# Slot attention: layernorms applied by ScalarE in place of VectorE, with the shift made by GpSimd

**Profile.** How to read it: one execution, slowest core, us unless ns; L and a number is a source line. 1 busy time by engine, 2 the same in 40 slices (tenths; PEclk the granted TensorE clock), 3 DMA queues, 4 the chain that set the end, 5 groups by cost and what they waited for, 6 DMA issues and landing times. The chain is left out here.

```text
span 3301.3 us, 56260 instructions
## 1 busy us (share of the span) xinstructions
PE 2748.2 (83%) x15450; PEld 1230.6 (37%) x15451; DVE 2116.1 (64%) x5279; ACT 1613.9 (49%) x2817; POOL 679.8 (21%) x861
## 2 busy tenths in 40 slices
PE   5457857789889898899889898899889898897688
PEld 3235522233333333333333333333333333333266
DVE  7882356676667676677667676676667676653245
ACT  3222203455555555555555555555555555564234
POOL 3442221212212121212122121212212121210000
PEclk8778957899999999999999999999999999999689
DMA  0003121212122212212122212212121212200000
GB/s 31 0 0 125 61 70 40 62 52 56 30 66 59 65 36 56 66 48 66 37 66 56 55 47 58 66 47 61 38 70 54 53 43 61 66 18 17 20 19 23
DMA packets 82598, 162.00 MB, mean 49 GB/s; under 512 B 28374, under 2 KB 69170, under 8 KB 76754
## 3 DMA queue, kind: packets, MB, share of 16 engines
q1 hardware_dynamic: 81298, 156.49, 17.1%
q0 software_dynamic: 1024, 2.10, 0.2%
HBM read 119.95 MB, written 36.25 MB: 47 GB/s over the span
## 5 line engine op out<-in xcount | busy, mean ns | idle before, releaser
L1198 ACT ACTIVATE tf_probs<-tf_s_ps 128x512 f32<-128x512 f32 x2016 | 1133.8, 597 | 912.9 <-PE tf_s_ps L1109 814.4
L1285 DVE TENSOR_REDUCE tf_neg_maxM<-tf_m_ps 128x1 f32<-128x512 f32 x1536 | 980.4, 678 | 264.1 <-PE tf_m_ps L1081 263.9
L1109 PE MATMUL tf_s_ps<-tf_q_hat,tf_k_hat 76*128 76x512 bf16 x1536 | 608.7, 400 | 122.0 <-DMA tf_q_hat<-tf_max_partsM 101.6
L1081 PE MATMUL tf_m_ps<-tf_k_hat,tf_q_hat 73*128 73x512 bf16 x1536 | 607.5, 404 | 58.2 <-DVE tf_neg_maxM L1285 30.2
L1293 DVE TENSOR_REDUCE tf_neg_maxC<-tf_m_ps 128x3 f32<-128x480 f32 (+2 forms) x552 | 317.4, 612 | 259.4 <-PE tf_m_ps L1092 259.3
L1135 PE MATMUL tf_o_ps<-tf_probs,tf_v_aug 128*9 128x512 f32 x3072 | 406.3, 601 | 0.0
L1081 PEld LDWEIGHTS tf_m_ps<-tf_k_hat,tf_q_hat 73*128 73x128 bf16 x1536 | 153.0, 100 | 571.9 <-DVE tf_neg_maxM L1285 398.3
L1092 PE MATMUL tf_m_ps<-tf_ck_hat,tf_cq_hat 73*128 73x160 bf16 x1536 | 205.6, 244 | 123.9 <-DMA tf_cq_hat<-tf_cq_rows 101.6
L1109 PEld LDWEIGHTS tf_s_ps<-tf_q_hat,tf_k_hat 76*128 76x128 bf16 x1536 | 154.0, 101 | 292.0 <-ACT tf_probs L1198 116.7
L1092 PEld LDWEIGHTS tf_m_ps<-tf_ck_hat,tf_cq_hat 73*128 73x128 bf16 x1536 | 119.2, 101 | 336.5 <-issue 164.5
L848 POOL TENSOR_TENSOR tf_roped<-tf_own,tf_partner 128x512 f32<-128x512 f32 (+1 forms) x96 | 104.2, 1085 | 528.5 <-DVE tf_partner L1268 528.5
(11 more groups left out here) (339 smaller groups left out, 3565.6 us busy)
## 6 DMA issues: line engine op xcount, KB each, us to landing
tf_q_hat<-tf_q_rows SPq DMA_DIRECT2D x24, 1152.0 KB
tf_k_hat<-tf_k_rows SPq DMA_DIRECT2D x72, 384.0 KB
tf_cq_hat<-tf_cq_rows SPq DMA_DIRECT2D x24, 1152.0 KB
tf_q_rows<-tf_parts_q SPq DMA_DIRECT2D x24, 384.0 KB, 2.6
tf_k_rows<-tf_parts_k SPq DMA_DIRECT2D x24, 384.0 KB, 2.6
tf_cq_rows<-tf_parts_cq SPq DMA_DIRECT2D x24, 384.0 KB, 2.5
tf_ck_hat<-tf_ck_rows SPq DMA_DIRECT2D x72, 120.0 KB
moe_w_in<-in_m_in_dram SPq DMA_DIRECT2D x8, 512.0 KB, 6.7
```

The source lines that it names most:

```text
L1081: mm(m_banks[st.bank_of("M", piece)][:, :], q_hat[b][0:ROWS_MAX, head, q * P:(q + 1) * P], k_hat[b][0:ROWS_MAX, head, :], start=True, stop ...
L1109: last = mm(out[:, :], k_hat[b][0:ROWS_ALL, head, kt * P:(kt + 1) * P], q_hat[b][0:ROWS_ALL, head, :], start=True, stop=True)
L1198: nc.scalar.activation(probs[c % PROBS][:, :], s_banks[st.bank_of("S", piece)][:, :], ACT.Exp)\
L1285: nc.vector.tensor_reduce(neg_max["M"][:, piece[2]:piece[2] + 1], m_banks[st.bank_of("M", piece)][:, :], AX.X, ALU.max, negate=True).then_ ...
```

**Old kernel.**

- median of 3 runs: 3312.98 us (3308.83 to 3433.79)
- the profiled execution: 3303.06 us, span 3301.3 us
- busy share of the span: PE 83%, VectorE 64%, ScalarE 49%, GpSimd 21%
- the three rounds of the slot attention: 28.0 to 96.3, 96.3 to 164.5, 164.5 to 236.0 us
- busy in the middle round (68.2 us): PE 36.41, VectorE 56.55, ScalarE 19.63, GpSimd 30.83 us
- granted TensorE clock in the middle round: 0.78 of full

**Reference program.**

```python
x_in = _ln(x, lnkv_g, lnkv_b)                     # x: the context
k = x_in @ wk + bk
v = x_in @ wv + bv
slots = q_mu + jnp.exp(q_logsig) * noise          # noise: layernorm of the main x
for _ in range(3):
    prev = slots
    q = _ln(slots, lnq_g, lnq_b) @ wq + bq
    logits = jnp.einsum('bnd,bkd->bnk', k, q) / scale
    attn = jax.nn.softmax(logits, axis=-1) + EPS_ATTN
    attn = attn / jnp.sum(attn, axis=1, keepdims=True)
    upd = jnp.einsum('bnk,bnd->bkd', attn, v)
    slots = upd @ wu + bu + prev
    h = _ln(slots, lnm_g, lnm_b) @ w1 + b1
    slots = jax.nn.gelu(h, approximate=False) @ w2 + b2 + slots
    slots = _ln(slots + x_cls[:, None, :], lnp_g, lnp_b)
```

**Patch.** In the three rounds ScalarE writes `xh` as rstd * slots + shift, one activation a tile, where VectorE wrote it as (slots - mean) * rstd. GpSimd makes the shift, -mean * rstd, with two more small instructions in each step: one before the two that make rstd and one behind them. ScalarE's order is new: all four batches of the first layernorm stand before its first take of a turned tile, the second layernorm's stand among the takes, and the third's at the end of the round. The layernorms ahead of the rounds stay on VectorE.

```diff
--- before.py
+++ after.py
@@ -108,6 +108,8 @@
         mv = sb("mv", [P, TILES, 2])
         rstd = sb("rstd", [P, TILES])
         minus_half = sb("minus_half", [P, TILES])
+        neg_mean = sb("neg_mean", [P, TILES])
+        shift = sb("shift", [P, TILES])
 
         l_ps = [ps(f"l_ps{i}", [P, SEQ]) for i in range(2)]
         s_ps = [ps(f"s_ps{i}", [P, 2, SEQ]) for i in range(2)]
@@ -133,6 +135,7 @@
             "share_ready", "attn_ready", "mass_ready", "prev_ready", "gain_done")
         out_ready, out_free, round_done, x_added, cls_ready = mem.sems(
             "out_ready", "out_free", "round_done", "x_added", "cls_ready")
+        mean_negated, pow_done = mem.sems("mean_negated", "pow_done")
 
 
 
@@ -212,6 +215,15 @@
                 return nc.gpsimd.tensor_tensor(out[:, c:c + count], out[:, c:c + count], minus_half[:, c:c + count],
                                                ALU.pow)
 
+            def shift_step(c, count, n):
+                nc.gpsimd.tensor_scalar(neg_mean[:, c:c + count], mv[:, c:c + count, 0], -1.0, None, ALU.mult)\
+                    .then_inc(mean_negated, 1)
+                rstd_step(mv, rstd, c, count, n + 2).then_inc(pow_done, 1)
+                pool.wait_ge(mean_negated, n + 1)
+                pool.wait_ge(pow_done, n + 1)
+                nc.gpsimd.tensor_tensor(shift[:, c:c + count], neg_mean[:, c:c + count], rstd[:, c:c + count], ALU.mult)\
+                    .then_inc(rstd_done, 1)
+
             pool.wait_ge(ctx_aggr, 1)
             rstd_step(c_mv, c_rstd, 0, 2 * BATCH, 0).then_inc(c_rstd_done, 1)
             pool.wait_ge(x_aggr, 1)
@@ -224,7 +236,7 @@
                 for b in NB:
                     n = ln_n(r, 0, b)
                     wait_apart(pool, aggr_done, n + 1, passed["pool"])
-                    rstd_step(mv, rstd, b * QT, QT, n + 2).then_inc(rstd_done, 1)
+                    shift_step(b * QT, QT, n)
                 for b in NB:
                     pool.wait_ge(round_done, rb(r, b) + 1)
                     nc.gpsimd.tensor_tensor(tiles(prev, b), tiles(slots, b), over_tiles("bu", QT), ALU.add)\
@@ -365,6 +377,13 @@
                                          scale=col(gain) if gain else 1.0).then_inc(l_free, 1)
 
             with act.Fori(0, ROUNDS) as r:
+                def normalise(kind, b):
+                    act.wait_ge(rstd_done, ln_n(r, kind, b) + 1)
+                    for t in range(b * QT, (b + 1) * QT):
+                        last = nc.scalar.activation(xh[:, t, :], slots[:, t, :], affine, bias=shift[:, t:t + 1],
+                                                    scale=rstd[:, t:t + 1])
+                    last.then_inc(xh_done, 1)
+
                 def exps(b):
                     act.wait_ge(bias_ready, rb(r, b) + 1)
                     for t in range(2):
@@ -373,6 +392,8 @@
                                                     accum_out=total[:, b, t:t + 1])
                     last.then_inc(exp_done, 1)
 
+                for b in NB:
+                    normalise(0, b)
                 take(r, TURN_Q, turned, affine, "q_b", "q_g", NB[0:2])
                 take(r, QUERY, q_t, affine, "bq", None, NB[0:2])
                 exps(0)
@@ -382,9 +403,16 @@
                 take(r, QUERY, q_t, affine, "bq", None, NB[3:4])
                 exps(2)
                 exps(3)
-                for pair in (NB[0:2], NB[2:4]):
-                    take(r, TURN_M, turned, affine, "m_b", "m_g", pair)
-                    take(r, HIDDEN, hid, ACT.Gelu, "b1", None, pair)
+                normalise(1, 0)
+                normalise(1, 1)
+                take(r, TURN_M, turned, affine, "m_b", "m_g", NB[0:2])
+                normalise(1, 2)
+                normalise(1, 3)
+                take(r, HIDDEN, hid, ACT.Gelu, "b1", None, NB[0:2])
+                take(r, TURN_M, turned, affine, "m_b", "m_g", NB[2:4])
+                take(r, HIDDEN, hid, ACT.Gelu, "b1", None, NB[2:4])
+                for b in NB:
+                    normalise(2, b)
 
         @block.vector
         def _(dve):
@@ -431,13 +459,6 @@
                         layernorm_stats(tiles(slots, b), stats[:, t, :], mv[:, t, :], QT, aggr_done, ln_n(r, kind, b) + 3)
                     return run
 
-                def normalise_slots(kind):
-                    def run(b):
-                        t = slice(b * QT, (b + 1) * QT)
-                        dve.wait_ge(rstd_done, ln_n(r, kind, b) + 1)
-                        normalise(tiles(xh, b), tiles(slots, b), mv[:, t, :], rstd[:, t], QT).then_inc(xh_done, 1)
-                    return run
-
                 def maxima(b):
                     dve.wait_ge(s_ready, rb(r, b) + 1)
                     nc.vector.tensor_reduce(neg_max[:, b, :], s_ps[b % 2][:, :, :], AX.X, ALU.max, negate=True)\
@@ -475,10 +496,10 @@
                     dve.wait_ge(prev_ready, r * (2 * BATCH) + BATCH + b + 1)
                     nc.vector.tensor_tensor(flat(slots, b), out_ps(b), flat(prev, b), ALU.add).then_inc(out_free, 1)
 
-                staggered(stats_of(0, round_done), normalise_slots(0))
+                staggered(stats_of(0, round_done))
                 staggered(maxima, shares)
-                staggered(add_update, stats_of(1, u_free), normalise_slots(1))
-                staggered(add_out, stats_of(2, out_free), normalise_slots(2))
+                staggered(add_update, stats_of(1, u_free))
+                staggered(add_out, stats_of(2, out_free))
 
                 dve.wait_ge(round_done, rb(r, 2) + BATCH)
                 for b in NB[2:4]:
```

**After the run.** Change in run time: +0.26%.

The kernel after took 3312.14 us (median of 12 runs, 3305.93 to 3317.81) against 3306.48 us of the kernel before beside it. The ratio is 1.0026, with a 95% interval from 1.0014 to 1.0037: slower by 8.6 us, between 4.6 and 12.2. It is not the ratio of the two medians, which lie 5.7 us apart: one slow run of the kernel before, of 3433.79 us, is left out of it. A later comparison of the same pair gave 1.0040 (1.0024 to 1.0056), or 13 us.

What follows compares the result with a forecast made beforehand. VectorE's own queue was taken to mostly set the pace in the middle round. Terms of +2.7, +0.2 and +0.7 us sum to +3.6 us a round, +11 us in three, giving 3323 us, range 3303 to 3340 us.

Steps and rivals of the forecast that it cites:

- The forecast's opening: Middle slot-attention round: VectorE is busy 56.55 of 68.20 us, so its own queue mostly sets the pace.
- GpSimd's step, from one batch to the next: First layernorm: two more small instructions, 0.6 us in all, make each of four GpSimd steps 1.95 us.
- four normalisations on ScalarE: Layernorms in the rounds: ScalarE does four 128x128 activations in about 1.1 us.
- start of the first maxima after the round's start: Round's start: all four first layernorms precede the first take, so the maxima start at 113.1, 2.7 us later.
- attention behind it: Attention after the first maxima: the forecast's sum has no term for it, 0 us.
- up to and with the second layernorm: Second layernorm: gains the long VectorE pass's cost, loses the same waiting for activations and Gelu table; about +0.2 us.
- the round's end: GpSimd sets the pace: three steps grow 1.8 us in all, idle time takes up 1.1, leaving +0.7 us.
- ScalarE's price: Normalisation on ScalarE: one 128x128 activation takes 277 ns.
- TensorE's clock: TensorE's work before the first maxima: two products in 3.6 us and half of 3.7 us of scores.
- The second layernorm: Second layernorm in each round: what the long VectorE pass had cost is gained and lost again by waiting, about +0.2 us.
- The way to not slower: Slot rounds: GpSimd steps near 1.4 us, takes off the chain; half of roughly 10 us overlap loss returns, about 3298 us.

**Why the prediction was right, and which of its steps were not.**

**The time and its direction were right.** 3323 us was forecast, a third of a per cent above before, with a range of 3303 to 3340; 3312 was measured, with a ratio of 1.0026 (1.0014 to 1.0037), and 1.0040 in a second comparison. Most of the 11 us between 3323 and 3312 is the starting point: the forecast added 10 us to 3313, the median of three runs of the kernel before, whose median was 3306.5 us in twelve. The reason given, that the work taken from VectorE turns into waiting while new work lands on the chain, holds: in the middle round VectorE's busy time fell from 56.8 to 33.9 us, and the round grew from 68.5 to 74.6 us. The forecast's opening, that VectorE's own queue mostly sets the pace of a round, was too strong: even with ScalarE's order changed (below) and GpSimd's steps still long, 23 us less work on VectorE made the middle round only 0.9 us shorter than before.

**The main cause.** The chain that starts each layernorm runs through GpSimd's step (the small instructions that make rstd and the shift of a batch) and ScalarE's queue, and the change lengthened both. ScalarE's order is the larger avoidable part. With the first takes (ScalarE's readings of turned tiles out of PSUM) moved ahead of normalising batches 2 and 3, and the first Gelus ahead of the second layernorm's batches 2 and 3, the slot stage (from the first bn_stats of round 1 to the last addition) took 201.1 us in place of 224.5, under the 205.7 us of the kernel before, and the whole kernel ran at 0.9948 of before (0.9932 to 0.9964), though ScalarE still did the normalising and GpSimd the shift. The first of the two moves alone gave 13.7 of the 23.4 us. GpSimd's longer step is the other half of the chain: its two small instructions alone, added to the kernel before, made the stage 11.9 us longer (whole kernel 1.0022), and left out of the kernel after (which then computes something else) they made it 17.5 us shorter. The two overlap and must not be added.

**The sum for the stage was too small: 3.6 us a round forecast, 6.1 measured.** The maxima below are VectorE's row maxima of the scores, which the attention starts from. Term by term in the middle round:

| Term | Forecast | Measured |
|---|---|---|
| GpSimd's step, from one batch to the next | 1.95 us | 2.10 us |
| four normalisations on ScalarE | 1.1 us | 1.65 us |
| start of the first maxima after the round's start | +2.7 us | +4.5 us |
| attention behind it | 0 | -1.3 us |
| up to and with the second layernorm | +0.2 us | +2.3 us |
| the round's end | +0.7 us | +0.7 us |

Of the 1.8 us by which the first maxima came later than forecast, 0.8 lie ahead of the first take (it started 11.5 us after the round's start, 10.7 were forecast), where the first two terms stand, and 1.0 between the take and the maxima (7.3 us, 6.3 forecast), where TensorE's clock stands.

- *ScalarE's price was read from the wrong row.* The forecast took 277 ns from an activation with neither a bias nor a scale read from a column of memory. The normalisation has both. Rows of the kernel before had the price: at 128x512 an activation without them took 597 ns, with a bias column 688 ns, with bias and scale columns 778 ns, about 90 ns for each. 277 + 180 is 457 ns; the trace after shows 481 ns. The rows of the kernel before, then of the kernel after (busy us, mean ns, idle before and releaser):

```profile
L364 ACT ACTIVATE slot_turned<-slot_l_ps,slot_cols 128x512 f32<-128x512 f32 x24 | 18.3, 778 | 95.7 <-PE slot_l_ps L295 95.7
...
L1827 ACT ACTIVATE moe_gate<-moe_g_ps 128x512 f32<-128x512 f32 x22 | 13.1, 597 | 36.5 <-PE moe_g_ps L1785 36.5
...
L364 ACT ACTIVATE slot_q_t<-slot_l_ps,slot_cols 128x512 f32<-128x512 f32 x12 | 8.3, 688 | 10.2 <-PE slot_l_ps L301 10.2
```

```profile
L383 ACT ACTIVATE slot_xh<-slot_slots,slot_shift,slot_rstd 128x128 f32<-128x128 f32 x144 | 58.9, 481 | 63.3 <-POOL slot_shift L224 63.3
...
L1841 ACT ACTIVATE moe_slot_xt<-moe_xt_ps 128x128 f32<-128x128 f32 x22 | 6.1, 277 | 15.6 <-PE moe_xt_ps L1792 15.6
```

  The Trainium skill, "ScalarE: Activation LUTs", section "What ACT_TABLE_LOAD costs", gives 186 ns plus 0.833 ns an element, and about 93 ns more for each pointer operand (a bias or scale read from such a column), with back-to-back activations overlapping by about 93 ns. For 128 elements with two operands that comes to an estimate of 479 ns, and 1.64 us for four in a row; the trace agrees with 481 ns and 1.65 us.

- *TensorE's clock was taken as it had been before.* Up to the first maxima the granted clock was 0.62 in the kernel before and 0.53 after, close to the lower level of 1.2 GHz, and the eight score products took 4.55 us in place of 3.71. TensorE had stood idle longer (20.5 us in place of 18.5 before its first work in the round, and 3.8 us more before the takes' products), but that this was the reason is not shown: in the kernels with only the first takes moved and with both moves, TensorE had the same idle times ahead of the scores (20.5 and 0.98 us in the middle round), and the products took 3.70 us in the one and 4.33 in the other. In the attention behind the maxima the granted clock was 1.00 in place of 0.89, the full 2.4 GHz, four products of the queries took 1.96 us in place of 3.55, and 1.3 us of the round came back. Those products, before and after:

```profile
114.11 3.55 PE L301 MATMUL slot_l_ps<-slot_turned,slot_w 128*128 128x512 f32 x4 [2.66 <-ACT slot_turned L364]
```

```profile
124.93 1.96 PE L313 MATMUL slot_l_ps<-slot_turned,slot_w 128*128 128x512 f32 x4 [1.17 <-ACT slot_turned L376]
```

- *The second layernorm was thought to be free, as what its long VectorE pass had cost was to be gained back.* The first Gelu was put behind the normalisation of batches 2 and 3 (3.18 us; the table load stood before it in the kernel before too). It started 5.4 us later after the round's start, 2.3 us more than the delay it inherited from the maxima (3.2 us by then): 3.1 us more behind the second take, which itself came 0.8 us sooner after the first update. Moved ahead, the Gelu started 42.6 us after the round's start in place of 50.1. ScalarE before, then after:

```profile
138.68 0.78 ACT L364 ACTIVATE slot_turned<-slot_l_ps,slot_cols 128x512 f32<-128x512 f32 x1 [3.41 <-PE slot_l_ps L295]
139.47 1.28 ACT L364 ACT_TABLE_LOAD   x1
140.77 0.69 ACT L364 ACTIVATE slot_hid<-slot_l_ps,slot_cols 128x512 f32<-128x512 f32 x1
```

```profile
147.35 0.78 ACT L376 ACTIVATE slot_turned<-slot_l_ps,slot_cols 128x512 f32<-128x512 f32 x1 [0.54 <-PE slot_l_ps L307]
148.03 3.18 ACT L383 ACTIVATE slot_xh<-slot_slots,slot_shift,slot_rstd 128x128 f32<-128x128 f32 x8
151.22 1.28 ACT L376 ACT_TABLE_LOAD   x1
152.51 1.26 ACT L376 ACTIVATE slot_hid<-slot_l_ps,slot_cols 128x512 f32<-128x512 f32 x2
```

  The gain from the long VectorE pass was there, but it did not last: VectorE's first addition behind the Gelu came after 2.0 us in place of 4.6, yet in VectorE's fixed order the statistics of batch 1 stand behind the addition of batch 2, and they started 9.1 us after the Gelu in both kernels.

- *The way to not slower* was that the steps stay near 1.4 us and the takes off the chain, at 3298 us. With GpSimd's two instructions left out (a kernel that computes something else) and the order as it was, the kernel ran at 0.9987 of before (0.9978 to 0.9997), about 4 us faster; with the takes and Gelus moved ahead and the steps still long, at 0.9948, about 17 us faster. The road was there; the change itself met neither of its two conditions. Of those 17 us the stage, as profiled, shows only 4.6.

**Two misses offset each other.** The stage lost 18.9 us, not 11, but the whole kernel lost only 8.6 us (4.6 to 12.2), 13 in the second comparison. A plain pause that delayed the end of the stage by 20.3 us in the kernel before cost 13.9 us (8.9 to 18.9), so a whole time that grows by less than the stage is seen without the change too, though that interval almost reaches the 20.3 us. In all seven comparisons with the kernel before, the whole time moved by 5 to 13 us less up, or more down, than the stage. The cause is not known: all stages are set against one execution of the kernel before, and the stretch behind the stage took 3052 us in one execution of the kernel after and 3064 in another. That the forecast's 10 us came near the mark is in part luck.

**What to carry to other kernels.**

When work moves to another engine, its place in that engine's fixed queue weighs as much as its length: put what a consumer already waits for (the take of a turned tile, the first Gelu) ahead of normalising the later batches. Price the moved instruction from a row with the same kinds of operands as well as the same shape, and count every small instruction in a step through which each batch passes. Work saved on the engine with the highest busy share is worth little where that engine then waits for a longer chain.

**What the runs showed of the hardware.**

- In the kernel before VectorE's 128x128 tensor_scalar took 0.34 us alone (four took 1.1), and four took 4.95 us while GpSimd ran four 128x512 passes beside them. ScalarE's four activations took 1.65 us with or without those passes (in the middle round those of batch 3, from 112.33 us, ran beside them, those of batch 1, from 108.14 us, did not). The Trainium skill, "GPSIMD Engine Reference", section "8. Key points", says that GpSimd shares its SBUF interfaces with VectorE, with contention when a VectorE instruction runs in a two-port mode or has two SBUF inputs; the trace agrees that they contend (4.95 us in place of 1.1), and no run shows the mode. The GpSimd passes were not faster without the contender: 4.93 us for four after, 4.93 us before too.
- Taking those long passes away was worth little here. VectorE's 4.95 us pass had held the maxima at 110.41, about 1.7 us beyond the scores that it needed, if these took half of the 3.71 us of eight products (an estimate).
- A table load between an Identity and a Gelu took 1.28 us and no more: in the kernel after the Gelu at 152.51 us came 1.29 us after the load's start at 151.22. An Identity behind a Gelu (at 160.44 us) needed no load, and the one load at the start of a round (at 99.09 us) fell into ScalarE's idle time.
